# Staging the next block's normalised input in the output tile instead of a shared scratch tile

## The chip, the cores and the metric

The kernel runs on all 8 cores of one Trainium2 chip, four on each of its two dies. Each core works on 4096 of the 2 x 16384 tokens by itself; the cores don't exchange anything and don't wait for each other. The metric is the device time of the slowest core in microseconds (us).

## What is computed

One transformer layer on x of shape (2, 16384, 2048) in float32: an RWKV attention and a feed-forward part with 4-bit weights, each with a layer normalisation ahead of it and one behind it. Cut to what matters:

```python
x = x + _layernorm(_L0_attn_ref(_layernorm(x), ...))
x = x + _layernorm(_L0_ffn_ref(_layernorm(x), ...))

# attention: mix each token with the one before it, project to k, v, r,
# run the WKV recurrence over the tokens, gate with sigmoid(r), project with Wo
k = einsum('btd,ed->bte', x * time_mix_k + last_x * (1 - time_mix_k), Wk)   # v, r alike
return einsum('btd,ed->bte', wkv * sigmoid(r), Wo)

# feed-forward: 4-bit weights with a scale per 64 inputs, 2048 -> 8192 -> 2048, plus LoRA
x2 = relu(x1 @ w_up + b_up + x1 @ w_up_lora_a @ w_up_lora_b)
return x2 @ w_down + b_down + x2 @ w_down_lora_a @ w_down_lora_b
```

## The kernel before

**Order of the work.** A preparation phase turns all weights into transposed bf16 copies in device memory, and a warm-up computes the recurrence's state from the 128 tokens ahead of the core's own. Then a loop runs over 8 blocks of 512 tokens (`TB`), each of 4 tiles of 128 tokens (`TBT`, `TT`). In a block: the mixing and the key, value and receptance projections (L719, one 128x512 matmul for each pair of channel groups) with the WKV recurrence; the output projection (L563); the normalisation and addition of the attention's result (loop L853 to L863) and the normalisation ahead of the feed-forward (loop L865 to L876); the up projection (L911); the down projection (L563, its results copied to OA at L963); and the tail loop L968 to L984, which the change touches.

**The tail loop.** For each tile t of 128 tokens: `ln_stats` (L234 to L260) takes the sums over y, a 128 x 2048 quarter of OA, by two passes on ACT, Identity (L236) and Square (L239), of which only the accumulated sums are used; the full-size outputs go to a tile that nobody reads, here `xn_tok` (`XT` in the code). Small operations on DVE (L242 to L251) and on ACT (L254 Ln, L257 Exp) make mean and 1/std. DVE normalises y in place (L972) and adds it to the residual X (L976). POOL's queue stores X (L979). Then, in all blocks but the last, `xload_ln1(b + 1, t)` prepares the same tile of the next block: SP's queue loads x into X (L660), `ln_stats` runs over it, again with `xn_tok` for the unused outputs; DVE writes the normalised x to `xn_tok` (L666); PE transposes it, 16 times 128 x 128 in four groups (L267), and DVE copies each group from PSUM to XN as bf16 (L271). So one tile's chain goes over ACT, DVE, a store, a load, ACT, DVE, PE and DVE, and then the next tile's begins. Ahead of block 0 `xload_ln1` runs for the four tiles alone, without y.

**What sets the order.** Each engine executes its instructions in the order in which `emit` is called; DMAs are issued in order by the queues of SP and POOL. `emit` also notes, for every key that an instruction names in `r` (reads) and `w` (writes), the last writer and the readers since, and makes the instruction wait for them. All uses of `xn_tok` have the one key `"xn_tok"`. OA has a key for every 512 columns (`okeys(0)` to `okeys(15)`); tile t has the four keys `t * 4` to `t * 4 + 3`. In `ln_stats` the unused output is a write like any other:

```python
p.emit("s", lambda e, a=src_ap, j=junk_ap, cc=c: e.activation(
    out=j, in_=a, func=AF.Identity, accum_out=SSUM[:, cc:cc + 1]),
    r=src_keys, w=list(junk_keys) + ["ssum" + ks])
```

The loop L865 to L876 in the middle of a block uses `xn_tok` in the same way for the normalisation ahead of the feed-forward (L868 writes it, L267 reads it). The loop L853 to L863 ahead of it runs `ln_stats` with `xn_tok`, L857 and L861 on y alone, without a tile of x in between.

Of the kernel before, what the change touches and what calls it, by code (L numbers as in the profile page):

```python
# [100 lines left out]
def build_program(nblocks=NBLK, debug=False):  # L101
    nc = bass.Bass("TRN2", target_bir_lowering=False)
    p = Prog()
# [26 lines left out]
    out = nc.dram_tensor("out", [TC, D], F32, kind="ExternalOutput").ap()  # L130
# [22 lines left out]
    OA, o_off = sb("Oar", [TT, 16 * 512], F32)  # L153
# [3 lines left out]
    XT, _ = sb("xn_tok", [TT, D], F32)  # L157
# [28 lines left out]
    SMEAN, _ = sb("smean0", [TT, 8], F32)  # L186
# [3 lines left out]
    SRSTD, _ = sb("srstd0", [TT, 8], F32)  # L190
# [12 lines left out]
    def xkeys(t):  # L203
        return ["X%d" % (2 * t), "X%d" % (2 * t + 1)]

    def okeys(slot):
        return "O%d" % slot
# [26 lines left out]
    def ln_stats(src_ap, src_keys, junk_ap, junk_keys, c=0):  # L234
        ks = "%d" % c
# [4 lines that stand above are left out]
            out=j, in_=a, func=AF.Square, accum_out=SSQ[:, cc:cc + 1]),  # L240
            r=src_keys, w=list(junk_keys) + ["ssq" + ks])
        p.emit("v", lambda e, cc=c: e.tensor_scalar_mul(  # L242
            SMEAN[:, cc:cc + 1], SSUM[:, cc:cc + 1], 1.0 / D),
            r=["ssum" + ks], w=["smean" + ks])
        p.emit("v", lambda e, cc=c: e.scalar_tensor_tensor(
            SMSQ[:, cc:cc + 1], SSUM[:, cc:cc + 1], 1.0 / (D * D), SSUM[:, cc:cc + 1],
            ALU.mult, ALU.mult), r=["ssum" + ks], w=["smsq" + ks])
        p.emit("v", lambda e, cc=c: e.tensor_scalar(
            out=SVAR[:, cc:cc + 1], in0=SSQ[:, cc:cc + 1], scalar1=1.0 / D, scalar2=EPS,
            op0=ALU.mult, op1=ALU.add), r=["ssq" + ks], w=["svar" + ks])  # L250
        p.emit("v", lambda e, cc=c: e.tensor_sub(  # L251
            SVAR[:, cc:cc + 1], SVAR[:, cc:cc + 1], SMSQ[:, cc:cc + 1]),
            r=["smsq" + ks], w=["svar" + ks])
        p.emit("s", lambda e, cc=c: e.activation(  # L254
            out=SSTD[:, cc:cc + 1], in_=SVAR[:, cc:cc + 1], func=AF.Ln),
            r=["svar" + ks], w=["sstd" + ks])
        p.emit("s", lambda e, cc=c: e.activation(  # L257
            out=SRSTD[:, cc:cc + 1], in_=SSTD[:, cc:cc + 1],
            func=AF.Exp, scale=NEGH[:, 0:1]),
            r=["sstd" + ks, "negh"], w=["srstd" + ks])  # L260

    def transpose_group(src_ap, src_keys, n, dst_ap, dst_keys, dst_eng="v"):
        trap, trkey = nexttr()
        def tfn(e, a=src_ap, nn=n, bk=trap):
            last = None
            for j in range(nn):
                last = e.transpose(bk[:, j * TT:(j + 1) * TT],  # L267
                                   a[:, j * TT:(j + 1) * TT], IDF)
            return last
        p.emit("t", tfn, r=list(src_keys) + ["identf"], w=[trkey])  # L270
        p.emit(dst_eng, lambda e, bk=trap, d=dst_ap, nn=n: e.tensor_copy(  # L271
            d, bk[:, 0:nn * TT].rearrange("p (j c) -> p j c", j=nn)),
            r=[trkey], w=dst_keys)
# [8 lines left out]
           w=["TK0"], dma=True)  # L282
    p.emit("s", lambda e: e.copy(out=ONEB, in_=TK[0][:1, 0:512]),
           r=["TK0"], w=["onebf"])
    p.emit("g", lambda e: e.dma_start(out=onesd, in_=ONEB), r=["onebf"],
           w=["onesd"], dma=True)
    p.emit("y", lambda e: e.dma_start(out=L1E[RK:RK + 1, :], in_=onesd),
           r=["onesd"], w=["l1ones"], dma=True)
    p.emit("y", lambda e: e.dma_start(out=L2E[RK:RK + 1, :], in_=onesd),
           r=["onesd"], w=["l2ones"], dma=True)  # L290

    def cm_load(src, dst_ap, dst_key, post=None):
# [9 lines left out]
        if post:  # L302
# [4 lines left out]
           r=["lamcm"], w=["lamcm"])  # L307
    p.emit("s", lambda e: e.activation(out=LAM, in_=LAM, func=AF.Exp,
                                       scale=NEG1[:, 0:1]),
           r=["lamcm", "neg1"], w=["lamcm"])  # L310
    cm_load(tf_in, UCM, "ucm")
    p.emit("s", lambda e: e.activation(out=UCM, in_=UCM, func=AF.Exp),
           r=["ucm"], w=["ucm"])
# [20 lines left out]
    def lora_b(srcB, srcb, n, dram):  # L334
        for c in range(n // 512):
# [22 lines left out]
           w=["bdnx"], dma=True)  # L358
# [3 lines left out]
           r=xkeys(0), w=xkeys(0), dma=True)  # L362
    xp = X[0:1, 0:D]
    p.emit("v", lambda e: e.reduce_sum(SSUM[0:1, 0:1], xp, axis=AX.X),
           r=xkeys(0), w=["ssum0"])
    p.emit("s", lambda e: e.activation(out=XT[0:1, :], in_=xp, func=AF.Square,
                                       accum_out=SSQ[0:1, 0:1]),
           r=xkeys(0), w=["xn_tok", "ssq0"])
    p.emit("v", lambda e: e.tensor_scalar_mul(SMEAN[0:1, 0:1], SSUM[0:1, 0:1], 1.0 / D),
           r=["ssum0"], w=["smean0"])  # L370
# [4 lines left out]
        out=SVAR[0:1, 0:1], in0=SSQ[0:1, 0:1], scalar1=1.0 / D, scalar2=EPS,  # L375
        op0=ALU.mult, op1=ALU.add), r=["ssq0"], w=["svar0"])
    p.emit("v", lambda e: e.tensor_sub(SVAR[0:1, 0:1], SVAR[0:1, 0:1], SMSQ[0:1, 0:1]),
           r=["smsq0"], w=["svar0"])
# [4 lines left out]
           r=["sstd0", "negh"], w=["srstd0"])  # L383
    p.emit("v", lambda e: e.tensor_scalar(
        out=xp, in0=xp, scalar1=SMEAN[0:1, 0:1], scalar2=SRSTD[0:1, 0:1],
        op0=ALU.subtract, op1=ALU.mult),
        r=xkeys(0) + ["smean0", "srstd0"], w=xkeys(0))
    for g in range(4):
        trap, trkey = nexttr()

        def tfn(e, gg=g, bk=trap):
# [10 lines left out]
            r=[trkey], w=["bcol"])  # L402
# [83 lines left out]
    def wut_dst(rr, cc):  # L486
# [4 lines left out]
        out=TK[1][0:NH, 0:TT], in_=bup_in.rearrange("(s q) -> s q", q=TT)),  # L491
        w=["TK1"], dma=True)
# [3 lines left out]
        r=["TK1", "identf"], w=[trkeyb])  # L496
    p.emit("v", lambda e, bk=trapb: e.tensor_copy(BUPC, bk[:, 0:NH]),
           r=[trkeyb], w=["bupc"])
# [35 lines left out]
    def proj_tokmajor(lhs_fn, lhs_keys_fn, wsrc3d_fn, n_s, banks,  # L534
# [34 lines left out]
        for i, (xfn, xreads) in enumerate(extra_units):  # L569
# [12 lines left out]
           r=xkeys(0), w=xkeys(0), dma=True)  # L582
    ln_stats(X[:, 0:D], xkeys(0), XT, ["xn_tok"], c=0)
    p.emit("v", lambda e: e.tensor_scalar(
        out=XT, in0=X[:, 0:D], scalar1=SMEAN[:, 0:1], scalar2=SRSTD[:, 0:1],
        op0=ALU.subtract, op1=ALU.mult),
        r=xkeys(0) + ["smean0", "srstd0"], w=["xn_tok"])
# [44 lines left out]
    for s in range(ND):  # L632
# [4 lines left out]
               r=[okeys(s)], w=["sc_p"])  # L637
        p.emit("v", lambda e: e.tensor_scalar_mul(
            SC["sc_p"][:, 0:TT], SC["sc_p"][:, 0:TT], VALID[:, 0:1]),
            r=["sc_p", "valid"], w=["sc_p"])  # L640
        p.emit("v", lambda e, a=vap: e.tensor_mul(
            SC["sc_pv"][:, 0:TT], SC["sc_p"][:, 0:TT], a),
            r=["sc_p", "VR%d" % s], w=["sc_pv"])
# [3 lines left out]
            r=["sc_pv", "lamcm"], w=["sc_sa"])  # L647
# [3 lines left out]
            r=["sc_p", "lamcm"], w=["sc_sb"])  # L651
        p.emit("v", lambda e, ss=s: e.tensor_copy(
            CA[:, ss:ss + 1], SC["sc_sa"][:, TT - 1:TT]),
            r=["sc_sa"], w=["carrya"])
        p.emit("v", lambda e, ss=s: e.tensor_copy(
            CB[:, ss:ss + 1], SC["sc_sb"][:, TT - 1:TT]),
            r=["sc_sb"], w=["carryb"])

    def xload_ln1(b, t):
        p.emit("y", lambda e, bb=b, tt_=t: e.dma_start(  # L660
            out=X[:, tt_ * D:(tt_ + 1) * D],
            in_=xin[(bb * TBT + tt_) * TT:(bb * TBT + tt_ + 1) * TT, :]),
            w=xkeys(t), dma=True)
        xap = X[:, t * D:(t + 1) * D]
        ln_stats(xap, xkeys(t), XT, ["xn_tok"], c=t)
        p.emit("v", lambda e, a=xap, cc=t: e.tensor_scalar(  # L666
            out=XT, in0=a, scalar1=SMEAN[:, cc:cc + 1], scalar2=SRSTD[:, cc:cc + 1],
            op0=ALU.subtract, op1=ALU.mult),
            r=xkeys(t) + ["smean%d" % t, "srstd%d" % t], w=["xn_tok"])
        for g in range(4):  # L670
            dst = XN.rearrange("p (s c) -> p s c", s=ND)[:, g * 4:g * 4 + 4,
                                                        t * TT:(t + 1) * TT]
            transpose_group(XT[:, g * 512:(g + 1) * 512], ["xn_tok"], 4,
                            dst, ["XN%d" % (g * 4 + j) for j in range(4)])

    for t in range(TBT):
# [2 lines left out]
    for b in range(nblocks):  # L679
# [116 lines left out]
        def rproj_hook(oc):  # L796
# [37 lines left out]
            r=["XN%d" % s for s in range(ND)], w=["bcol"])  # L834

        wot_r = wot.rearrange("(s q) ee -> q s ee", q=TT)
        for ec in range(NEC):
# [9 lines left out]
            for t in range(TBT):  # L847
                p.emit("s", lambda e, bk=banks[t], tt_=t, e2=ec: e.copy(
                    out=OA[:, (tt_ * 4 + e2) * 512:(tt_ * 4 + e2 + 1) * 512],
                    in_=PB[bk][:]),  # L850
                    r=["PB%d" % banks[t]], w=[okeys(t * 4 + ec)])

        for t in range(TBT):  # L853
# [4 lines left out]
                out=a, in0=a, scalar1=SMEAN[:, cc:cc + 1], scalar2=SRSTD[:, cc:cc + 1],  # L858
                op0=ALU.subtract, op1=ALU.mult),
                r=okl + ["smean%d" % (t + 4), "srstd%d" % (t + 4)], w=okl)  # L860
            p.emit("v", lambda e, a=oap, tt_=t: e.tensor_add(  # L861
                X[:, tt_ * D:(tt_ + 1) * D], X[:, tt_ * D:(tt_ + 1) * D], a),
                r=okl + xkeys(t), w=xkeys(t))  # L863

        for t in range(TBT):  # L865
            xap = X[:, t * D:(t + 1) * D]
# [236 lines left out]
```

How the kernel before makes its waits and increments, by code:

```python
        @block.sync  # L995
        def _(sync):
            eng_holder["y"] = sync
            for waits, fn, sem, inc in p.q["y"]:
                for s2, c2 in waits.items():
                    sync.wait_ge(sems[s2], c2)
                if fn is not None:
                    inst = fn(sync)
                    if inc:
                        inst.then_inc(sems[sem], inc)
# [1 line left out]
        @block.tensor  # L1006
        def _(tensor):
            for waits, fn, sem, inc in p.q["t"]:
                for s2, c2 in waits.items():
                    tensor.wait_ge(sems[s2], c2)
                if fn is not None:
                    inst = fn(tensor)
                    if inc:
                        inst.then_inc(sems[sem], inc)
# [1 line left out]
        @block.vector  # L1016
        def _(vector):
            for waits, fn, sem, inc in p.q["v"]:
                for s2, c2 in waits.items():
                    vector.wait_ge(sems[s2], c2)
                if fn is not None:
                    inst = fn(vector)
                    if inc:
                        inst.then_inc(sems[sem], inc)
# [1 line left out]
        @block.scalar  # L1026
        def _(scalar):
            for waits, fn, sem, inc in p.q["s"]:
                for s2, c2 in waits.items():
                    scalar.wait_ge(sems[s2], c2)
                if fn is not None:
                    inst = fn(scalar)
                    if inc:
                        inst.then_inc(sems[sem], inc)
```

## Time and profile before

| | |
|---|---|
| median of 2 runs | 9980.22 us (9976.68 to 9983.76) |
| profiled execution | 9984.94 us |
| its span on the slowest core, core 4 | 9983.4 us |
| spans of the 8 cores | 9933.1 to 9983.4 us |
| PE busy | 6699.2 us, 67% of the span |
| DVE, ACT, POOL busy | 29%, 20%, 10% |

The profile is one execution, and its page and trace are those of core 4. PE is TensorE's matmul, PEld its loading of weights, DVE VectorE, ACT ScalarE, POOL GpSimd, SP SyncE; L followed by a number is a line of the kernel. In a row of the timeline the first number is the start in us from the beginning of the span, the second the duration; behind the engine and the line stand the operation, output <- inputs, the shapes and, in brackets, how long the engine stood idle ahead of it and what ended that. In the windows a row is a stretch of the span; PEclk is the clock granted to TensorE as a share of its full 2.4 GHz.

### The profile page before, as it was taken

What the parts mean: (1) busy time and instruction counts of PE and PEld (TensorE: products, weight loads), DVE (VectorE), ACT (ScalarE), POOL (GpSimd) and SP (SyncE); (2) the same over time, 40 slices, a digit from 0 to 9 for tenths busy, and PEclk for the clock granted to TensorE, in tenths of its full rate; (3) what the DMA queues carried; (4) which work ended last, traced back from release to release, by engine and by line L of the source; (5) the groups of instructions that cost most, each with busy time, mean ns of one, the idle gap of its engine ahead of it and who ended that gap; (6) DMA issues with size and microseconds to landing.
All of it is one profiled execution on the core that took longest, in us unless ns stands there. A gap on an engine that the chain in (4) does not pass through costs nothing.

```text
span 9983.4 us, 88544 instructions; the slowest of 8 cores (9933.1 to 9983.4 us)
## 1 busy us (share of the span) xinstructions
PE 6699.2 (67%) x30502; PEld 3313.0 (33%) x30502; DVE 2882.7 (29%) x5142; ACT 1978.2 (20%) x2666; POOL 1016.6 (10%) x1037
## 2 busy tenths in 40 slices
PE   1444444679476967498549946794679575966498
PEld 1444443234232433243214422342234232433243
DVE  1444444610262015400450045103610163015401
ACT  2333331220113111310131012201220113111310
POOL 1111110011010101010101000110001010101010
PEclk8666666889788988799779967896889787988799
DMA  3777775345343535153525433443445342535164
GB/s 103 223 227 226 228 226 122 88 97 137 98 106 72 135 103 125 47 135 121 115 59 121 133 95 87 96 140 88 94 89 139 104 106 66 134 110 120 47 132 133
DMA packets 1368930, 1204.28 MB, mean 121 GB/s; under 512 B 1045753, under 2 KB 1212363, under 8 KB 1335601
## 3 DMA queue, kind: packets, MB, share of 16 engines
q1 hardware_dynamic: 1224338, 661.34, 25.9%
q0 software_dynamic: 144160, 537.29, 19.8%
q8 instruction: 259, 4.24, 0.2%
q14 instruction: 173, 1.42, 0.0%
HBM read 1063.91 MB, written 134.57 MB: 120 GB/s over the span
## 4 chain that ended last, share of the span: by engine, by line
PE 59%; DVE 17%; ACT 12%; DMA 7%; issue 4%; DVEq 0%; SPq 0%; ACTq 0%; POOLq 0%; POOL 0%
PE pb L563 21%; PE pb L911 18%; PE pb L719 10%; PE pb L450 4%; ACT xn_tok L239 3%; ACT xn_tok L236 3%; DVE Oar L437 2%; PE pb L267 2%; DMA Xar<-x 2%; ACT Xar L433 2%; DVE scant L754 2%; PE pb L915 2%; DVE scant L758 2%; DMA wut<-Oar 1%; DMA out<-Xar 1%
## 5 line engine op out<-in xcount | busy, mean ns | idle before, releaser
L911 PE MATMUL pb<-XNar,wh 128*128 128x512 bf16 x8192 | 1856.8, 380 | 0.0
L563 PE MATMUL pb<-wh,VRar 128*128 128x512 bf16 x6144 | 1385.4, 389 | 683.2 <-DVE VRar L810 485.7
L719 PE MATMUL pb<-MXar,wh 128*128 128x512 bf16 x4096 | 945.0, 394 | 321.4 <-DVE MXar L694 217.1
L267 PE MATMUL pb<-identf,xn_tok 128*128 128x128 f32 x1040 | 231.3, 415 | 1286.8 <-DVE xn_tok L666 857.8
L563 PEld LDWEIGHTS pb<-wh,VRar 128*128 128x128 bf16 x6144 | 608.6, 100 | 1457.9 <-issue 774.8
L911 PEld LDWEIGHTS pb<-XNar,wh 128*128 128x128 bf16 x8192 | 759.2, 98 | 963.7 <-issue 117.6
L450 PE MATMUL pb<-identf,Oar 128*128 128x128 f32 x2048 | 458.9, 417 | 746.0 <-DVE Oar L437 746.0
L719 PEld LDWEIGHTS pb<-MXar,wh 128*128 128x128 bf16 x4096 | 408.3, 100 | 855.7 <-issue 406.6
L450 PEld LDWEIGHTS pb<-identf,Oar 128*128 128x128 f32 x2048 | 416.7, 225 | 781.0 <-issue 781.0
L267 PEld LDWEIGHTS pb<-identf,xn_tok 128*128 128x128 f32 x1040 | 210.8, 225 | 1309.7 <-issue 1309.7
L942 DVE CAST l2e<-pb 16x512 bf16<-16x512 f32 x8 | 5.4, 679 | 2100.0 <-PE pb L938 2100.0
L963 DVE COPY Oar<-pb 128x512 f32<-128x512 f32 x128 | 79.5, 684 | 1737.3 <-PE pb L953 1737.3
L236 ACT ACTIVATE xn_tok<-Oar 128x2048 f32<-128x2048 f32 x64 | 122.1, 1907 | 2036.8 <-DVE Oar L963 1923.3
L900 POOL DMA_DIRECT2D wh<-wut x256 | 295.0, 1152 | 2244.4 <-PE pb L915 2059.4
L563 PE MATMUL pb<-wh,MXar 128*128 128x512 bf16 x2048 | 447.2, 379 | 0.0
L563 PE MATMUL pb<-wh,scant 128*128 128x512 bf16 x2048 | 447.2, 379 | 0.0
L719 PE MATMUL pb<-VRar,wh 128*128 128x512 bf16 x2048 | 443.3, 379 | 0.0
L460 ACT CAST Oar<-pb 128x512 bf16<-128x512 f32 x384 | 225.1, 586 | 904.8 <-DVE Oar L455 851.2
L455 DVE CAST Oar<-pb 128x512 bf16<-128x512 f32 x384 | 265.6, 692 | 458.5 <-PE pb L450 320.2
L437 DVE SCALAR_TENSOR_TENSOR Oar<-Xar 128x2048 f32<-128x2048 int32 x128 | 293.4, 2292 | 336.7 <-ACT Xar L433 336.7
L545 POOL DMA_DIRECT2D wh<-wdt x256 | 192.4, 752 | 1746.5 <-PE pb L563 1524.1
L925 ACT ACTIVATE VRar<-pb,bupc 128x512 bf16<-128x512 f32 x256 | 176.0, 688 | 910.7 <-PE pb L915 910.7
(148 smaller groups left out, 5861.8 us busy)
## 6 DMA issues: line engine op xcount, KB each, us to landing
wh<-wut SPq DMA_DIRECT2D x256, 512.0 KB
wh<-wut POOLq DMA_DIRECT2D x256, 512.0 KB, 5.6
wh<-wdt SPq DMA_DIRECT2D x256, 512.0 KB
wh<-wdt POOLq DMA_DIRECT2D x256, 512.0 KB, 3.9
Xar<-wupq SPq DMA_DIRECT2D x64, 1024.0 KB
Xar<-wdnq SPq DMA_DIRECT2D x64, 1024.0 KB
wh<-wkt SPq DMA_DIRECT2D x80, 512.0 KB
wh<-wvt SPq DMA_DIRECT2D x80, 512.0 KB
```

What stands on the lines that cost most here:

```text
L236: p.emit("s", lambda e, a=src_ap, j=junk_ap, cc=c: e.activation(out=j, in_=a, func=AF.Identity, accum_out=SSUM[:, cc:cc + 1]), r=src_keys, ...
L239: p.emit("s", lambda e, a=src_ap, j=junk_ap, cc=c: e.activation(out=j, in_=a, func=AF.Square, accum_out=SSQ[:, cc:cc + 1]), r=src_keys, w= ...
L267: last = e.transpose(bk[:, j * TT:(j + 1) * TT], a[:, j * TT:(j + 1) * TT], IDF)
L433: p.emit("s", lambda e, b=psc, d=sx: e.copy(out=d.rearrange("p (a b) -> p a b", a=32), in_=b.unsqueeze(2).broadcast_to([TT, 32, 64])), r=[ ...
L437: p.emit("v", lambda e, b=inb, s2=sx, d=dq: e.scalar_tensor_tensor(d, b, -7.5, s2, ALU.add, ALU.mult), r=ink + sxk, w=dqk)
L450: last = e.transpose(bk[:, j * TT:(j + 1) * TT], d[:, s * TT:(s + 1) * TT], IDF)
L455: p.emit("v", lambda e, gg=g, bk=trap, t=tb: e.tensor_copy(t.rearrange("p (s c) -> p s c", s=ND)[:, gg * 4:gg * 4 + 4, :], bk[:, 0:4 * TT] ...
L460: p.emit("s", lambda e, gg=g, bk=trap, t=tb: e.copy(out=t.rearrange("p (s c) -> p s c", s=ND)[:, gg * 4:gg * 4 + 4, :], in_=bk[:, 0:4 * TT ...
L563: li = e.matmul(PB[banks[t]][:], lhs_fn(ss, t), a, start=ff, stop=ll)
L719: li = e.matmul(PB[bk][:], a[:, s * TT:(s + 1) * TT], rhs_fn(s), start=(s == 0), stop=(s == ND - 1))
L900: lambda e, a=buf, o2=oc: e.dma_start(out=a[:, 0:ND * TT].rearrange("p (s c) -> p s c", s=ND), in_=wut[o2].rearrange("(s q) hh -> q s hh", ...
L911: li = e.matmul(PB[bk][:], a[:, s * TT:(s + 1) * TT], XN[:, s * 512:(s + 1) * 512], start=(s == 0), stop=False)
```

## The change

`xload_ln1` no longer uses `xn_tok`. It takes the quarter of OA that belongs to the same tile t, 2048 columns, as `stage`: the unused outputs of the two statistics passes over x go there, then the normalised x, and the transposes read it from there, each group by the one key of its 512 columns. The statistics of y in the tail loop, and both loops in the middle of a block, go on using `xn_tok`.

```diff
--- before.py
+++ after.py
@@ -662,15 +662,17 @@
             in_=xin[(bb * TBT + tt_) * TT:(bb * TBT + tt_ + 1) * TT, :]),
             w=xkeys(t), dma=True)
         xap = X[:, t * D:(t + 1) * D]
-        ln_stats(xap, xkeys(t), XT, ["xn_tok"], c=t)
-        p.emit("v", lambda e, a=xap, cc=t: e.tensor_scalar(
-            out=XT, in0=a, scalar1=SMEAN[:, cc:cc + 1], scalar2=SRSTD[:, cc:cc + 1],
+        stage = OA[:, t * 4 * 512:(t + 1) * 4 * 512]
+        skeys = [okeys(t * 4 + j) for j in range(4)]
+        ln_stats(xap, xkeys(t), stage, skeys, c=t)
+        p.emit("v", lambda e, a=xap, cc=t, st2=stage: e.tensor_scalar(
+            out=st2, in0=a, scalar1=SMEAN[:, cc:cc + 1], scalar2=SRSTD[:, cc:cc + 1],
             op0=ALU.subtract, op1=ALU.mult),
-            r=xkeys(t) + ["smean%d" % t, "srstd%d" % t], w=["xn_tok"])
+            r=xkeys(t) + ["smean%d" % t, "srstd%d" % t], w=skeys)
         for g in range(4):
             dst = XN.rearrange("p (s c) -> p s c", s=ND)[:, g * 4:g * 4 + 4,
                                                         t * TT:(t + 1) * TT]
-            transpose_group(XT[:, g * 512:(g + 1) * 512], ["xn_tok"], 4,
+            transpose_group(stage[:, g * 512:(g + 1) * 512], [skeys[g]], 4,
                             dst, ["XN%d" % (g * 4 + j) for j in range(4)])
 
     for t in range(TBT):
```

## Rows read from the trace of the kernel before

**Rows 1.** The page, parts 1 and 4.
```profile
PE 6699.2 (67%) x30502; PEld 3313.0 (33%) x30502; DVE 2882.7 (29%) x5142; ACT 1978.2 (20%) x2666; POOL 1016.6 (10%) x1037
...
PE 59%; DVE 17%; ACT 12%; DMA 7%; issue 4%; DVEq 0%; SPq 0%; ACTq 0%; POOLq 0%; POOL 0%
```

**Rows 2.** Windows, core 4: stretch; busy us (count) by engine; clock; DMA share; GB/s.
```profile
4698.00:4861.00 163.00, 20.27 (x77) 14.42 (x76) 62.50 (x128) 36.01 (x48) 6.80 (x8) 0.52 0.26 78
4861.00:4990.00 129.00, 128.70 (x585) 57.86 (x586) 63.79 (x150) 11.08 (x19) 20.75 (x18) 0.98 0.69 146
```

**Rows 3.** By line, L267: duration ns min/median/max; waits in us, times.
```profile
L267 PE MATMUL pb<-identf,xn_tok x1040: 272/421/449, 1508.1 to 9455.2; 128*128 128x128 f32 x174
...
  DVE xn_tok L666: 857.8, 32
  DVE xn_tok L868: 421.3, 32
```

**Rows 4.** By line, L236, its waits in us, times.
```profile
  PE pb L267: 215.8, 40
  DVE XNar L271: 42.3, 8
```

**Rows 5.** Timeline between two blocks: start, us, engine, instruction, idle before.
```profile
4723.40 0.29 ACT L257 ACTIVATE srstd<-sstd,negh 128x1 f32<-128x1 f32 x1
...
4723.80 1.35 DVE L666 TENSOR_SCALAR xn_tok<-Xar,smean,srstd 128x2048 f32<-128x2048 f32 x1 [0.79 <-ACT srstd L257]
...
4725.41 3.65 PE L267 MATMUL pb<-identf,xn_tok 128*128 128x128 f32 x16 [27.33 <-DVE xn_tok L666]
...
4729.15 1.91 ACT L236 ACTIVATE xn_tok<-Oar 128x2048 f32<-128x2048 f32 x1 [5.45 <-PE pb L267]
4729.16 0.69 DVE L271 CAST XNar<-pb 128x512 bf16<-128x512 f32 x1 [0.16 <-PE pb L267]
...
4733.35 0.15 DVE L248 TENSOR_SCALAR svar<-ssq 128x1 f32<-128x1 f32 x1 [1.87 <-ACT xn_tok L239]
```

**Rows 6.** Timeline, the same place at the first and last of 24.
```profile
1643.86 1.43 DVE L271 CAST XNar<-pb 128x512 bf16<-128x512 f32 x2 [0.16 <-PE pb L267]
...
1648.79 0.15 DVE L248 TENSOR_SCALAR svar<-ssq 128x1 f32<-128x1 f32 x1 [1.87 <-ACT xn_tok L239]
...
8989.24 0.69 DVE L271 CAST XNar<-pb 128x512 bf16<-128x512 f32 x1 [0.16 <-PE pb L267]
...
8993.43 0.15 DVE L248 TENSOR_SCALAR svar<-ssq 128x1 f32<-128x1 f32 x1 [1.87 <-ACT xn_tok L239]
```

**Rows 7.** Timeline in the middle of a block, chain of y alone.
```profile
4148.69 2.29 DVE L861 TENSOR_TENSOR Xar<-Xar,Oar 128x2048 f32<-128x2048 f32 x1
4148.84 0.19 ACT L236 ACTIVATION_READ_ACCUMULATOR xn_tok<-Oar 128x1 f32 x1
4149.12 1.91 ACT L239 ACTIVATE xn_tok<-Oar 128x2048 f32<-128x2048 f32 x1
4150.90 0.15 DVE L242 TENSOR_SCALAR smean<-ssum 128x1 f32<-128x1 f32 x1
4150.96 0.15 DVE L245 SCALAR_TENSOR_TENSOR smsq<-ssum 128x1 f32<-128x1 f32 x1
...
4151.23 0.15 DVE L248 TENSOR_SCALAR svar<-ssq 128x1 f32<-128x1 f32 x1
...
4152.03 0.29 ACT L257 ACTIVATE srstd<-sstd,negh 128x1 f32<-128x1 f32 x1
4152.24 1.90 ACT L236 ACTIVATE xn_tok<-Oar 128x2048 f32<-128x2048 f32 x1
```

**Rows 8.** Timeline, from the chain to the key projection.
```profile
4799.90 4.62 POOL L708 DMA_DIRECT2D wh<-wkt  x4
...
4837.22 1.87 PE L719 MATMUL pb<-MXar,wh 128*128 128x512 bf16 x4 [8.79 <-DVE MXar L694]
```

**Rows 9.** By line, L976, duration ns min/median/max.
```profile
L976 DVE TENSOR_TENSOR Xar<-Xar,Oar x32: 2291/2292/2294, 2606.2 to 9974.1; 128x2048 f32<-128x2048 f32 x32
```

## The prediction

> **What bounds the kernel now.** I read the page first. TensorE is busy for 67% of the span, and the chain that ended last runs 59% over PE but also 17% over DVE, 12% over ACT and 7% over DMA [rows 1]: so there are stretches in which the matmuls stand still. The view of windows finds one of them: from 4698 to 4861 us, between the end of one block's down projection and the steady flow of the next block's key projection, PE is busy for 20.27 of 163 us, while in the 129 us after it PE is busy all the time [rows 2]. No engine and no DMA queue is full there (DVE 62.50 us, ACT 36.01 us, DMA share 0.26). It is a chain of single steps, each waiting for the one before, and what is cut from that chain is cut from the time of the core; no other core is waited for.
>
> The view by line says which wait PE names: the transposes at L267 waited 857.8 us in 32 waits for the normalisation at L666, the one that the change edits, and 421.3 us in 32 for its counterpart at L868, which it leaves alone [rows 3]. The same view of L236, the first statistics pass on ACT, shows the wait that the change aims at: 215.8 us in 40 waits for the transposes, and 42.3 us in 8 that the trace books on the copy behind them [rows 4]. That is 258.1 us in 48 waits, 5.38 each. In each chain of four tiles, three passes follow a tile that went through `xn_tok`: 3 x 8 = 24 waits are in the chains of `xload_ln1` (one ahead of block 0, seven between blocks), and 24 in the eight chains of L868.
>
> **The change, step by step.** It adds and removes no instruction. The normalised x tile and the unused outputs of x's two statistics passes go to a quarter of OA instead of `xn_tok`; shapes, types, engines and order are the same. Three things could move.
>
> 1. *The wait of ACT goes.* In the timeline of one of the 24 places [rows 5], ACT's Exp for tile t starts at 4723.40, DVE normalises x at 4723.80, PE transposes from 4725.41 to 4729.06, and only then, at 4729.15, does ACT begin the pass over y of tile t+1, since it writes its unused output to `xn_tok`. After the change `xn_tok` has no reader in this chain, y of tile t+1 has lain in OA since the last column chunk, and ACT can begin behind Exp. How soon is seen in the middle of a block, where such passes follow each other without a tile of x between them: Identity starts 0.21 us after the start of Exp (4152.03 to 4152.24) [rows 7]. That puts it at 4723.61, or 5.5 us sooner. From there ACT's side is ready for L248 after the same 4.20 us as before (4729.15 to 4733.35), at 4727.81.
>
> 2. *What is late next is DVE's queue.* The small operations L242 to L251 on y's sums stand in DVE's program behind the four copies of the transposes of tile t, and these end at 4729.16 + 0.69 = 4729.85 [rows 5], whatever ACT does. The middle of a block shows that DVE does not let them pass: the sum that L242 reads was there at 4148.84 + 0.19 = 4149.03, but L242 started at 4150.90, when the addition L861 ahead of it ended (4148.69 + 2.29 = 4150.98) [rows 7]. So L242 starts 0.08 us before the last copy's end, at 4729.77, and L248 follows it. How long after is not shown for sums that are all there: in [rows 7] L245 starts 0.06 us after L242 (4150.90 to 4150.96), and two such steps give 0.12; L248 came 0.33 us after L242 (4151.23), but there the second sum was itself only just read. That brackets L248 between 4729.89 and 4730.10 against 4733.35 before: 3.46 or 3.25 us sooner. I take the middle, 3.35, since the one row is of the same instruction and the other of one that waits for nothing. Everything behind it (L251, Ln, Exp, L972, L976, store, load) keeps its own length and moves by that.
>
> The Trainium skill speaks here against reading the 5.38 us of the wait as the gain: Perfetto Trace Analysis (section Tensor Engine Instruction) states that ACT, DVE and GpSimd are strict FIFO, unlike PE. By that rule the gain stops at the copies, 3.35 us a place; without it, it would be all of the wait. [rows 7] agree with the rule.
>
> 3. *Nothing is paid for the new place.* ACT's passes over x now write OA of tile t, which L976 of the same tile must have read; but the load of x itself waits for the store that waits for L976, so ACT gets no later start. The key projection that next writes OA begins after the last transposes. In block 0 the tiles of OA held the warm-up keys, which ACT itself read just before. Without that cover a pass would wait at most for L976, 2.29 us [rows 9].
>
> Is the distance the same at all 24 places? From the end of the last copy to L248 it is 3.50 us at the first (1643.86 + 1.43 = 1645.29 to 1648.79) and 3.50 at the last (8989.24 + 0.69 = 8989.93 to 8993.43) [rows 6], and 3.50 in [rows 5]. What is left of it after the change is 0.04 to 0.25, so the saving is the same everywhere, also in block 0, where four x tiles follow each other and no store stands between.
>
> Sum: 24 x 3.35 = 80.4 us; 24 x 3.25 = 78 and 24 x 3.46 = 83 at the bounds. The profiled execution took 9984.94 us (span 9983.4); less 80.4 that is 9904.5. The median of the runs shown is 9980.22, which would give 9899.8. I say 9903.
>
> *Is it given back behind the chain?* The fourth tile has no successor in its chain and gains nothing of its own; it comes earlier by 3 x 3.35 = 10 us. After it come the mixing on DVE and the first matmul of the key projection, at 4837.22, which waited for DVE (L694) and not for its weights. The weights' loads are issued behind the last store and the last x load (POOL's from 4799.90) [rows 8], so they move forward with the chain.
>
> **The rivals.**
>
> *A. The whole wait is gained.* If y's small operations did not stand behind the copies, the gain would be 24 x 5.38 = 129 us: 9856. For it speaks the size of the wait in [rows 4]; against it the order of DVE in [rows 7]. Chance 0.04.
>
> *B. Another wait takes the place of the one removed, or little comes of it.* The candidates are the OA tile and the hand-over to the key projection. If a pass over x had to wait for the OA tile, or the weights came 10 us late in each block, the time would stay near 9985, or lie between that and the forecast. Against: the order of load and L976, and L719's releaser in [rows 8]. Chance 0.07.
>
> *C. The passes get in each other's way, and it is slower.* ACT's two passes over y now run beside L666, the transposes and the copies, where ACT stood still before. The stretch from L666 to the last copy's end is 6.05 us (4723.80 to 4729.85) [rows 5]. Each us by which it grows takes one from the saving; from 3.35 us on (6.05 becoming 9.4) the kernel is slower. If ACT and the others took turns and it doubled, each place would lose 6.05 - 3.35 = 2.7 us: 24 x 2.7 = 65 us, or 10050. Against: the addition L861 took 2.29 us beside ACT's pass L239 [rows 7], and L976, which has ACT idle beside it, 2.292 [rows 9]; the last copy took its 0.69 us beside Identity [rows 5]. Transposes beside an ACT pass are not in these rows, so I don't take it at zero. Chance 0.03.
>
> The Trainium skill bears on C: SBUF — State Buffer (section Who interferes with whom) states that PE and ACT have ports of their own and that the only shared pair is that of DVE and GpSimd. By it the stretch stays 6.05 us; the rows agree for DVE beside ACT, and show nothing for PE.
>
> **The clock.** In the window of the chain the granted clock is 0.52, close to the lower level of 1.2 GHz, and 0.98 in the stretch after it [rows 2]. The change shortens PE's idle time ahead of a transposed tile by some 3 us, and PE is idle for most of this window with or without it; I expect the transposes at the same level. What the first matmuls pay is the same, since what stands between the last transposes and them is not touched.
>
> **How the numbers follow.** The forecast has 0.86, A 0.04, B 0.07, C 0.03. Its own range: the bounds of the sum reach from the median less the larger gain (9980.22 - 83 = 9897) to the profiled execution less the smaller (9984.94 - 78 = 9907). DVE may pay the 0.33 us of [rows 7] for each of the two steps ahead of L248, and not for both; that is 0.33 x 24 = 8 us more: 9915. On the other side, L267's single instructions range from 0.272 to 0.449 us [rows 3]; a tile's 16 may get a little faster where PE stands still for less, and 0.35 us a tile (an estimate, 22 ns an instruction) would be 8 us: 9890. With a few us for the spread of the runs I say 9885 to 9922; A, B and C lie outside, 0.14 together. Two per cent, about what a measurement of this kernel can tell from no change, is 200 us or 8.3 us at each place, more than the whole wait and more than all of rival C: faster by that 0.01, slower 0.01, within 0.98.
>
> **What would show it.** In the profile after: ACT's L236 on y of tiles 1 to 3 starting about 0.2 us after the start of L257 and beside the normalisation, and no longer 5.35 us behind it; L248 0.1 to 0.3 us after the last copy; the distance from one L972 to the next shorter by 3.35 us; of L236's waits for PE and for the copy only the 24 of L868's chain, some 129 us; PE's wait at L267 for the edited line down by about 80 us from 857.8 [rows 3]. The forecast is wrong if L248 follows ACT and not the copies, if the copies or transposes take longer than 0.69 and 3.65 us, or if the first matmul at L719 names a DMA as its releaser.

## The result, and the profile after

Against executions of the kernel before in the same session the changed kernel takes 0.9918 of the time, with a 95% interval of 0.9898 to 0.9937: 0.8% less, and within the 2% that count as no change. The profiled execution took 9889.80 us (span 9888.3 us, core 5; the other cores 9856.1 to 9883.8 us); three more took 9898.79 to 9902.14. The interval times 9980.22 gives 9878 to 9917 us, with 9898 in the middle; the forecast was 9903, between 9885 and 9922. In most executions of this comparison, of both kernels, the cores of one die or of both were granted a lower clock, so that the medians over all runs are 10425.51 us after, outside the range, and 10550.54 us before; the times compared below are of executions and dies to which that did not happen.

The page of after, parts 1 and 4, answers to [rows 1]. The busy times of PE, DVE and ACT are within 7 us of those before (6699.2 for PE), so the gain is idle time that is gone and no work:

```profile
PE 6706.0 (68%) x30502; PEld 3320.4 (34%) x30502; DVE 2878.8 (29%) x5142; ACT 1974.3 (20%) x2666; POOL 1014.1 (10%) x1037
...
PE 61%; DVE 18%; ACT 11%; DMA 5%; issue 4%; DVEq 0%; SPq 0%; ACTq 0%; POOLq 0%; POOL 0%
```

The windows of the same stretch between two blocks, and of the key projection behind it, answer to [rows 2]. The profile after is that of core 5. From the end of the down projection to the steady flow it is 150 us where it was 163 on core 4 (two different cores; below, each core is compared with itself). The engines' work in it is the same to 0.7 us, and the granted clock is 0.54, 0.52 before: near the lower level, 1.2 GHz:

```profile
4658.00:4808.00 150.00, 19.91 (x76) 14.40 (x76) 61.87 (x128) 35.69 (x48) 6.79 (x8) 0.54 0.29 84
...
4808.00:4937.00 129.00, 128.94 (x588) 58.06 (x589) 64.32 (x150) 11.07 (x19) 20.69 (x18) 0.98 0.73 147
```

By line, what the first pass L236 of ACT waits for (us, times), as in [rows 4], on core 5. The 258.1 us in 48 waits for the transposes and their copies are 130.0 us in 24, those of the chain of L870 (L868 before). The 24 of `xload_ln1` are gone:

```profile
  DMA Xar<-x: 438.1, 28
  PE pb L267: 114.2, 21
  DVE XNar L271: 15.8, 3
```

By line, what PE waits for ahead of the transposes L267, as in [rows 3]. To compare one core with itself I take core 1: the first line is of before, the second of after, where the line of the normalisation is L668. 851.1 less 768.7 is 82.4 us, over 24 places 3.43 us each:

```profile
  DVE xn_tok L666: 851.1, 32
```

```profile
  DVE Oar L668: 768.7, 32
```

Where it went is seen in the timeline of after at one of the 24 places, core 5 (start, us, engine, instruction, idle before and its releaser). It answers to [rows 5]:

```profile
4682.97 0.29 ACT L257 ACTIVATE srstd<-sstd,negh 128x1 f32<-128x1 f32 x1
4683.17 1.89 ACT L236 ACTIVATE xn_tok<-Oar 128x2048 f32<-128x2048 f32 x1
4683.37 1.35 DVE L668 TENSOR_SCALAR Oar<-Xar,smean,srstd 128x2048 f32<-128x2048 f32 x1 [0.79 <-ACT srstd L257]
...
4684.98 3.65 PE L267 MATMUL pb<-identf,Oar 128*128 128x128 f32 x16 [27.21 <-DVE Oar L668]
4685.25 1.91 ACT L239 ACTIVATE xn_tok<-Oar 128x2048 f32<-128x2048 f32 x1
...
4688.73 0.69 DVE L271 CAST XNar<-pb 128x512 bf16<-128x512 f32 x1 [0.16 <-PE pb L267]
4689.34 0.14 DVE L242 TENSOR_SCALAR smean<-ssum 128x1 f32<-128x1 f32 x1
4689.40 0.15 DVE L245 SCALAR_TENSOR_TENSOR smsq<-ssum 128x1 f32<-128x1 f32 x1
4689.46 0.15 DVE L248 TENSOR_SCALAR svar<-ssq 128x1 f32<-128x1 f32 x1
...
4690.66 1.35 DVE L974 TENSOR_SCALAR Oar<-Oar,smean,srstd 128x2048 f32<-128x2048 f32 x1 [0.79 <-ACT srstd L257]
```

ACT begins y of the next tile 0.20 us after the start of Exp, ahead of the normalisation of x, and has both sums long before 4689. But DVE reads the first of them only at 4689.34, behind the last copy (4688.73 + 0.69 = 4689.42), and L248 starts at 4689.46: 0.04 us after the copy's end, where it was 3.50. From the start of Exp to L248 it is 6.49 us, and was 9.95 (4723.40 to 4733.35). From one y normalisation to the next (L972 before, L974 after; core 1, the mean of the three in the first chain between blocks) it is 26.39 us, and was 29.68. It is the same at the first and the last of the 24 places, core 5, as in [rows 6]:

```profile
1640.16 0.69 DVE L271 CAST XNar<-pb 128x512 bf16<-128x512 f32 x1 [0.16 <-PE pb L267]
1640.89 0.15 DVE L248 TENSOR_SCALAR svar<-ssq 128x1 f32<-128x1 f32 x1
...
8897.73 0.69 DVE L271 CAST XNar<-pb 128x512 bf16<-128x512 f32 x1 [0.16 <-PE pb L267]
8898.46 0.15 DVE L248 TENSOR_SCALAR svar<-ssq 128x1 f32<-128x1 f32 x1
```

The hand-over to the next block is untouched: the first matmul of the key projection (L721, L719 before) still names DVE, and waits 8.78 us for it, 8.79 in [rows 8]:

```profile
4783.99 1.87 PE L721 MATMUL pb<-MXar,wh 128*128 128x512 bf16 x4 [8.78 <-DVE MXar L696]
```

### The profile page after: what moved, and what is told of

The parts are those of the page before. It is cut to its first block, busy times and chain, and to the rows that moved or that the text cites. A ratio compares the mean times of both kernels' runs of the same rounds, so it can differ in the third digit from the quotient of the medians.

```text
span 9888.3 us, 88532 instructions; the slowest of 8 cores (9856.1 to 9888.3 us)
## 1 busy us (share of the span) xinstructions
PE 6706.0 (68%) x30502; PEld 3320.4 (34%) x30502; DVE 2878.8 (29%) x5142; ACT 1974.3 (20%) x2666; POOL 1014.1 (10%) x1037
## 4 chain that ended last, share of the span: by engine, by line
PE 61%; DVE 18%; ACT 11%; DMA 5%; issue 4%; DVEq 0%; SPq 0%; ACTq 0%; POOLq 0%; POOL 0%
PE pb L563 22%; PE pb L913 18%; PE pb L721 10%; PE pb L450 5%; DVE Oar L437 3%; PE pb L267 2%; ACT Xar L433 2%; DMA Xar<-x 2%; DVE scant L756 2%; PE pb L917 2%; ACT xn_tok L239 2%; DVE scant L760 2%; ACT xn_tok L236 1%; DMA out<-Xar 1%; PE pb L940 1%
## 5 line engine op out<-in xcount | busy, mean ns | idle before, releaser
L721 PE MATMUL pb<-MXar,wh 128*128 128x512 bf16 x4096 | 945.2, 394 | 321.1 <-DVE MXar L696 216.9
L450 PE MATMUL pb<-identf,Oar 128*128 128x128 f32 x2048 | 462.4, 420 | 733.6 <-DVE Oar L437 733.6
L721 PEld LDWEIGHTS pb<-MXar,wh 128*128 128x128 bf16 x4096 | 408.5, 100 | 855.5 <-issue 406.8
L450 PEld LDWEIGHTS pb<-identf,Oar 128*128 128x128 f32 x2048 | 417.9, 226 | 768.2 <-issue 768.2
L267 PE MATMUL pb<-identf,Oar 128*128 128x128 f32 x512 | 114.9, 418 | 767.8 <-DVE Oar L668 767.8
L236 ACT ACTIVATE xn_tok<-Oar 128x2048 f32<-128x2048 f32 x64 | 121.7, 1902 | 1923.3 <-DVE Oar L965 1923.3
L721 PE MATMUL pb<-VRar,wh 128*128 128x512 bf16 x2048 | 443.3, 379 | 0.0
L267 PE MATMUL pb<-identf,xn_tok 128*128 128x128 f32 x528 | 117.5, 416 | 428.6 <-DVE xn_tok L870 420.8
L267 PEld LDWEIGHTS pb<-identf,Oar 128*128 128x128 f32 x512 | 104.3, 226 | 779.3 <-issue 779.3
```

The source lines that it names most:

```text
L267: last = e.transpose(bk[:, j * TT:(j + 1) * TT], a[:, j * TT:(j + 1) * TT], IDF)
L450: last = e.transpose(bk[:, j * TT:(j + 1) * TT], d[:, s * TT:(s + 1) * TT], IDF)
L721: li = e.matmul(PB[bk][:], a[:, s * TT:(s + 1) * TT], rhs_fn(s), start=(s == 0), stop=(s == ND - 1))
```

## The experiments

A kernel's time is here the median span of the four cores of a die, and of these the median over the dies that the section on the result leaves in; differences are against the kernel before in the same session. The changed kernel stands at 9881.7 us by this measure (14 dies, 9866.8 to 9892.0), the one before at 9963.2, 9953.7 and 9957.0 us in the three sessions (7, 5 and 7 dies, each within 15 us). The changed kernel was measured ahead of these sessions; its 9881.7 lies 72 to 82 us under them. A cell with two dies is good to some 10 us.

| kernel | us | against before | dies |
|---|---|---|---|
| the two unused outputs alone | 9941.9 | -21 | 2 |
| the normalised tile alone | 9871.5 | -92 | 2 |
| one quarter of OA for all tiles | 9889.1 | -74 | 2 |
| the change, y's chain ahead of the copies | 9837.2 | -126 | 4 |
| the change, and the same for L870 | 9786.2 | -168 | 2 |
| all y first, then all x | 9520.0 | -434 | 4 |
| the same with the shared tile | 9530.3 | -423 | 2 |
| all y first, and the same for L870 | 9425.6 | -528 | 4 |
| all y first, a key for each store | 9485.3 | -472 | 9 |
| the same with the shared tile | 9534.6 | -422 | 3 |
| all y first, a key for each store, and L870 | 9396.5 | -560 | 5 |

**Which half of the edit does it?** The change moves two things out of `xn_tok`: the unused outputs of the passes over x, and the normalised x. Each alone (diffs are against the changed kernel). The outputs alone:

```diff
-            out=st2, in0=a, scalar1=SMEAN[:, cc:cc + 1], ...
-            r=xkeys(t) + [...], w=skeys)
+            out=XT, in0=a, scalar1=SMEAN[:, cc:cc + 1], ...
+            r=xkeys(t) + [...], w=["xn_tok"])
-            transpose_group(stage[:, g * 512:(g + 1) * 512], [skeys[g]], 4,
+            transpose_group(XT[:, g * 512:(g + 1) * 512], ["xn_tok"], 4,
```

> Only the unused outputs of the two passes over x go to OA; the normalised x goes to the shared scratch tile as before the change. Theory (the wait is for the transposes that read the normalised x out of the tile into which y's pass wants to write): between blocks nothing is gained, since that tile still has its reader; ahead of block 0, where four x tiles follow each other and no y pass writes the scratch, the three waits go: 3 x 3.46 = 10 us. Span about 10 us under that of the kernel before; ACT's first pass keeps 45 of its 48 waits for PE or the copy. Rival (it is ACT's writes of x's unused outputs to a shared tile that serialise): 83 us under the kernel before, as with the whole change.

It gave 21 us, which two dies hardly tell from the 10 of the expectation; L236's waits (core 1) tell it, and are 45, three fewer than before:

```profile
  PE pb L267: 220.8, 41
  DVE XNar L271: 21.3, 4
```

The three that go are those of block 0, where an x tile follows an x tile. The normalised tile alone:

```diff
-        ln_stats(xap, xkeys(t), stage, skeys, c=t)
+        ln_stats(xap, xkeys(t), XT, ["xn_tok"], c=t)
```

> Only the normalised x goes to OA; the unused outputs of the passes over x stay in the shared scratch tile, which nobody then reads in this chain. Theory: the same as the whole change, 83 us under the kernel before, 24 waits of ACT's first pass left, all of the middle of a block. Rival (the unused outputs matter too): between the kernel before and the change.

It gave 92 us, no less than the whole change (72 to 82), and leaves the same 24 waits as the change (core 1):

```profile
  PE pb L267: 114.1, 21
  DVE XNar L271: 15.8, 3
```

So what held ACT was that its unused output was written to the tile which the transposes read. Where that output goes doesn't matter, as long as no transpose reads it.

**Is a tile of its own for each t needed?** One quarter of OA for all four:

```diff
-        stage = OA[:, t * 4 * 512:(t + 1) * 4 * 512]
-        skeys = [okeys(t * 4 + j) for j in range(4)]
+        stage = OA[:, 0:4 * 512]
+        skeys = [okeys(j) for j in range(4)]
```

> All four tiles of x are staged in the first quarter of OA. Theory (what is needed is one tile that y's pass does not write, not four): between blocks as with the change, since the next x comes some 20 us after the transposes: 21 x 3.46 = 73 us under the kernel before; ahead of block 0 x follows x into the same tile and the three waits are back. ACT's first pass has 27 waits for PE or the copy. Rival (each tile needs its own place): little or nothing gained between blocks.

It gave 74 us, and 27 waits are left (core 1):

```profile
  PE pb L267: 129.2, 24
  DVE XNar L271: 16.0, 3
```

Between blocks one stage is as good as four, since the next pass over x waits for its load anyway; the three additional waits are block 0's, where x tiles stand next to each other.

**Was it DVE's order that kept the rest of the wait?** The step on which the forecast of 9903 and rival A's 9856 part. Here the chain of y of the next tile is issued between the normalisation of x and its transposes, so that the copies stand behind it in DVE's program:

```diff
-    def xload_ln1(b, t):
+    def xload(b, t):
...
+    def xnorm(t):
...
+    def xtrans(t):
...
-                xload_ln1(b + 1, t)
+                if t > 0:
+                    xtrans(t - 1)
+                xload(b + 1, t)
+                xnorm(t)
+                if t == TBT - 1:
+                    xtrans(t)
```

> The change, with the statistics, normalisation, addition and store of y of tile t+1 emitted ahead of the transposes and copies of x of tile t. Theory (behind the removed wait it is DVE's order that holds y's small operations, 5.54 us possible, 3.46 had): the other 2.08 us come too, at the 21 places between blocks: 44 us more than the change, 127 us under the kernel before, about 9854; the distance from one y normalisation to the next some 2.1 us less than with the change (26.3). Rival 1 (ACT or the small chain itself holds it, DVE's order does not matter): same as the change, 9898. Rival 2 (the copies now fall in the way of the next tile, or the transposes wait): slower than the change.

It gave 126 us. The timeline of one place (core 1):

```profile
2633.04 0.29 ACT L257 ACTIVATE srstd<-sstd,negh 128x1 f32<-128x1 f32 x1
2633.24 1.90 ACT L236 ACTIVATE xn_tok<-Oar 128x2048 f32<-128x2048 f32 x1
...
2637.43 0.16 DVE L248 TENSOR_SCALAR svar<-ssq 128x1 f32<-128x1 f32 x1 [1.88 <-ACT xn_tok L239]
...
2638.64 1.35 DVE L981 TENSOR_SCALAR Oar<-Oar,smean,srstd 128x2048 f32<-128x2048 f32 x1 [0.79 <-ACT srstd L257]
...
2642.30 1.28 DVE L271 CAST XNar<-pb 128x512 bf16<-128x512 f32 x2
```

L248 now names ACT's pass L239 as its releaser and comes 4.39 us after the start of Exp; in the changed kernel 6.49, before 9.95. The copies come after the addition. So the whole 5.56 us (the 5.45 that ACT stood idle in [rows 5] and 0.1 more) were there to be had, and the order of DVE's program kept 2.10 of them back at each of the 21 places between blocks.

**Does the same edit do the same at the chain that the change leaves alone?** The loop of L870 with the stage in OA:

```diff
-            ln_stats(xap, xkeys(t), XT, ["xn_tok"], c=t)
+            stage = OA[:, t * 4 * 512:(t + 1) * 4 * 512]
+            skeys = [okeys(t * 4 + j) for j in range(4)]
+            ln_stats(xap, xkeys(t), stage, skeys, c=t)
...
-                r=xkeys(t) + ["smean%d" % t, "srstd%d" % t], w=["xn_tok"])
+                r=xkeys(t) + ["smean%d" % t, "srstd%d" % t], w=skeys)
...
-                transpose_group(XT[:, g * 512:(g + 1) * 512], ["xn_tok"], 4,
+                transpose_group(stage[:, g * 512:(g + 1) * 512], [skeys[g]], 4,
```

> The change, and the same staging in the loop in the middle of a block (the normalisation ahead of the feed-forward), which has 3 x 8 = 24 such places. Theory: the same 3.46 us at each, 83 us more than the change, 166 us under the kernel before, about 9815; no wait of ACT's first pass for PE or the copy is left. Rival (there the up projection behind it waits for something else, its weights or the clock of TensorE): less than 40 us more.

It gave 168 us. PE's wait for this line's tile (core 1; the first line is of the changed kernel) fell from 420.9 to 338.1, by 82.8 us, or 3.45 at each of its 24 places, and L236 waits for no transpose any more:

```profile
  DVE xn_tok L870: 420.9, 32
...
  DVE Oar L872: 338.1, 32
```

**What does the order of the tiles cost?** After the change the chain still alternates between y and x, and x must wait for its load, which waits for the store of y: 438.1 us in 28 waits on core 5. Here all four y tiles come first, then the four x tiles:

```diff
-    def xload_ln1(b, t):
+    def xload(b, t):
...
+    def xnorm(t):
...
-                xload_ln1(b + 1, t)
+                xload(b + 1, t)
+        if b + 1 < nblocks:
+            for t in range(TBT):
+                xnorm(t)
```

> The change, with the tail loop cut in two: first y of all four tiles (statistics, addition, store, load of the next x), then the normalisation and transposes of the four x tiles. Theory (the chain between blocks is one of single steps: y's steps of the next tile can lie beside the store and load of this one): a y tile takes 5.2 us as in the middle of a block, an x tile 7.4 us as ahead of block 0; the last normalisation of x comes 54 to 62 us sooner in each of 7 gaps, 380 to 430 us under the change, 9470 to 9520. Rival (four stores, four loads and the first weights now share the DMA engines, and the gap becomes bound by transfers): 9600 or more, with the passes over x waiting for loads.

It gave 434 us against the kernel before. That is 362 under the changed kernel, short of the 380 to 430 that were expected, but far from a gap bound by transfers (9600 or more). L236's waits for loads fell to 137.2 us in 27 (core 1). Its timeline shows what is left: the four y tiles are normalised 5.19 us apart (2585.57, 2590.77, 2595.96, 2601.15), but the third and the fourth store wait for the landing of the store before, and with them the loads:

```profile
2595.15 0.56 POOL L984 DMA_DIRECT2D out<-Xar  x1 [4.66 <-DVE svar L248]
...
2604.40 0.53 POOL L984 DMA_DIRECT2D out<-Xar  x1 [8.69 <-DMA out<-Xar]
...
2610.81 1.91 ACT L236 ACTIVATE Oar<-Xar 128x2048 f32<-128x2048 f32 x1 [4.05 <-DMA Xar<-x]
...
2613.73 0.53 POOL L984 DMA_DIRECT2D out<-Xar  x1 [8.80 <-DMA out<-Xar]
```

The brackets count from POOL's instruction before. The additions of the third and the fourth tile (L981) ended at 2599.70 and 2604.89, so that these stores were issued 4.70 and 8.84 us behind them, where the first two followed 0.62 and 0.64 us behind theirs. All stores carry one key, `outw`, though they write different rows.

**Is the change still worth its 83 us in that order?** The same with the normalised x and the unused outputs back in `xn_tok`:

```diff
-        stage = OA[:, t * 4 * 512:(t + 1) * 4 * 512]
-        skeys = [okeys(t * 4 + j) for j in range(4)]
-        ln_stats(xap, xkeys(t), stage, skeys, c=t)
+        ln_stats(xap, xkeys(t), XT, ["xn_tok"], c=t)
...
-            out=st2, ...
+            out=XT, ...
...
-            transpose_group(stage[:, g * 512:(g + 1) * 512], [skeys[g]], 4,
+            transpose_group(XT[:, g * 512:(g + 1) * 512], ["xn_tok"], 4,
```

> The same cut of the tail loop, but with x through the shared scratch tile as in the kernel before. Theory: x now follows x into one tile, so the same wait stands at 3 places of each of 8 chains, 3.46 us each: 83 us over the run with the staging. Rival (the passes over x wait for their loads anyway, so the shared tile costs little): within 25 us of it.

No: it is only 10 us slower than with the stage, and the theory that the shared tile always costs its 3.46 us fell here. The waits for transposes and copies are there again, 41 of them, but those for loads have fallen (core 4, whose granted clock was 0.817 in this execution), since an x tile that is held up by the tile ahead finds its load landed:

```profile
  PE pb L267: 190.3, 35
  DVE XNar L271: 31.8, 6
  DMA Xar<-x: 49.4, 7
```

PE's wait for the x tiles is the same without the stage (423.3 us, this core) and with it (422.9, core 1 of the run before): the loads, behind their stores, set the pace. The two runs that follow with free stores test that.

**Do the two edits add where they don't meet?** All y first, and the edit of L870:

```diff
-            ln_stats(xap, xkeys(t), XT, ["xn_tok"], c=t)
+            stage = OA[:, t * 4 * 512:(t + 1) * 4 * 512]
+            skeys = [okeys(t * 4 + j) for j in range(4)]
+            ln_stats(xap, xkeys(t), stage, skeys, c=t)
...
+        if b + 1 < nblocks:
+            for t in range(TBT):
+                xnorm(t)
```

> All three: staging in both loops and the tail loop cut in two. Theory: the gains add, since they lie in different stretches: 83 us under the run with the cut tail loop alone, about 9390 to 9440. Rival (the freed time is lost to a common bound such as the weights or the clock): less than half of that.

It is 94 us faster than all y first alone, beside 96 us between the changed kernel and the one with the same edit: they add. Both are some 12 us more than the 82.8 us by which PE's wait fell, and where these are the rows don't show.

**Are the stores' waits false?** All y first with the stage, and a key for each store:

```diff
-                r=xkeys(t), w=["outw"], dma=True)
+                r=xkeys(t), w=["outw%d" % t], dma=True)
```

> The cut tail loop with staging, and each tile's store under a key of its own, so that a store no longer waits for the landing of the one before it. In the run with the cut loop the third and fourth store waited 8.7 and 8.8 us for that, and the pass over the fourth x tile stood 10 us for its load. Theory (these stores hold the loads of x, and the loads hold the passes): the fourth x comes 4 to 8 us sooner in each of 7 gaps, 30 to 56 us under the run with the cut loop, die median about 9465 to 9490 against 9520. Rival (stores, loads and first weights fill the DMA engines anyway): under 15 us.

35 us less than with the common key. The stores now follow y, 5.2 us apart (core 1), and L236's waits for loads are 73.7 us in 21, from 137.2 in 27:

```profile
2583.24 0.56 POOL L984 DMA_DIRECT2D out<-Xar  x1 [4.60 <-DVE svar L248]
...
2588.41 0.53 POOL L984 DMA_DIRECT2D out<-Xar  x1 [4.62 <-DVE svar L248]
...
2593.61 0.53 POOL L984 DMA_DIRECT2D out<-Xar  x1 [4.66 <-DVE svar L248]
```

**Does the shared tile cost again, once the loads come sooner?** The kernel with all y first and the shared tile, and a key for each store (the diff is against that kernel):

```diff
-                r=xkeys(t), w=["outw"], dma=True)
+                r=xkeys(t), w=["outw%d" % t], dma=True)
```

> The same without the staging: x through the shared scratch tile. Theory: the shared tile costs its 3.46 us only where the chain of x tiles is later than the loads; with the loads sooner it costs more than the 10 us that it cost with the cut loop alone, up to 83 us over the run with staging and free stores. Rival (the loads go on covering it): within 15 us of that run.

Yes, 49 us more than with the stage, against 10 under the common key; on core 5, PE's wait for the x tiles is 415.4 us, 382.1 with the stage. Freeing the stores brings the shared version nothing (9530.3 and 9534.6 us), since nearly all its waits are now for the transposes (core 5):

```profile
  PE pb L267: 226.3, 42
  DVE XNar L271: 27.6, 5
  DMA Xar<-x: 8.0, 4
```

**The three together:** the stage at both places, y first, a key for each store:

```diff
-            ln_stats(xap, xkeys(t), XT, ["xn_tok"], c=t)
+            ln_stats(xap, xkeys(t), stage, skeys, c=t)
...
-                r=xkeys(t), w=["outw"], dma=True)
+                r=xkeys(t), w=["outw%d" % t], dma=True)
...
+            for t in range(TBT):
+                xnorm(t)
```

> Staging in both loops, cut tail loop, free stores. Theory: the gain of the free stores adds to the run with the first three (die median 9427): 9370 to 9397. Rival: under 15 us of gain.

9396.5 us, 560 less than before (5.6%), and 29 less than the same with the common key, where 35 came above: near the edge of what was expected. Its fastest execution took 9411.21 us, beside 9980.67 for the fastest of the kernel before in that session. It beats both kernels.

## Why the prediction was right in its mechanism, and wrong in its range

*The step that failed: "a few us for the spread of the runs".* The sum set out from two executions of the kernel before, 9976.68 and 9983.76 us, and the profiled one, took the granted clock from two stretches of that one profile, and had no term for a lower clock over a whole execution. Over eleven executions the changed kernel took 9889.80 to 11001.05 us, and their median, 10425.51, lies 500 us above the range of 9885 to 9922; ten of the kernel before took 9975.01 to 10868.10. With a mean granted clock of 0.83 a die of the changed kernel took 9866.8 to 9892.0 us, with 0.80 down to 0.73 it took 10136 to 10993. One trace has both, that of the kernel with the shared tile and a key for each store: core 1 (clock 0.802, first line) and core 5 (0.841).

```profile
PE 7103.0 (72%) x30502; PEld 3400.8 (34%) x30502; DVE 2883.5 (29%) x5142; ACT 1975.8 (20%) x2666; POOL 1018.4 (10%) x1037
```

```profile
PE 6688.3 (70%) x30502; PEld 3306.2 (35%) x30502; DVE 2881.7 (30%) x5142; ACT 1975.1 (21%) x2666; POOL 1018.9 (11%) x1037
```

PE is busy for 415 us more with the same matmuls, in a span that is 408 us longer (9929.3 and 9521.7), while the transposes' waits for the x tiles are 425.7 and 415.4 us: there the time went to the matmuls and not to the chain of the forecast. Among executions at the clock of the profile the sum holds, as the next points show.

*What bounds the kernel.* Held. Busy times hardly changed, a chain of single steps became shorter, and the time fell by as much. Between the first x tile's and the last x tile's normalisation, core by core, it is 82.8 to 99.0 us shorter, in the middle 84. Core 4, slowest before, shows 99.0; there L236's waits for loads are also 11.5 us less (445.5 and 434.0), which the forecast had no term for.

*Step 1, ACT starts sooner.* Held: 0.20 us after the start of Exp, where 0.21 was forecast. 24 waits are gone and 24 left, 130.0 us where 129 was forecast. Moving the outputs or the normalised tile alone showed that the second is what frees ACT between blocks.

*Step 2, DVE's program is next.* Held, and this was the step that decided the size. With the copies behind y's chain the saving became 126 us, rival A's size; with them ahead it stayed at some 83. By the rule of the Trainium skill cited there (Perfetto Trace Analysis, section Tensor Engine Instruction: DVE works strictly in order) L242 cannot pass the copies; the trace of after agrees, with the first sum there at 4684.97 + 0.19 = 4685.16 and L242 at 4689.34. The term of this sum that was off, by little, is the start of L248 behind the last copy: 0.15 us was taken, the middle of 0.04 and 0.25; measured is 0.04. L242, L245 and L248, which all have their inputs, start 0.06 us apart. So it is 3.46 us at a place and 83 us in sum, and not 3.35 and 80.4: the upper bound of the sum, not its middle. 9980.22 less 83 is 9897, beside 9898 by the measured ratio. Neither of the two terms that widened the range to 9890 and 9915 came: the transposes still take 3.65 us, and no step took 0.33.

*Step 3, nothing is paid for the place in OA.* Held: even one quarter for all four tiles, with the reuse much closer, brought back no waits but the three of block 0 (it is 7 us over the changed kernel, which two dies hardly tell from nothing), and L721 still waits for DVE.

*The rivals.* A was wrong as the change stands, and right about what lies behind it. B: no other wait came, and all of the gain reached the end. C: from the start of L668 to the end of the last copy it is 6.05 us (4683.37 to 4689.42), the same as before, and the transposes take 3.65 us beside ACT's passes. That was the gap in the rows of before: the trace now agrees for PE, too, with the Trainium skill's SBUF — State Buffer (section Who interferes with whom).

*The clock in the chain.* Held: 0.54 in the stretch of the chain and 0.98 behind it, beside 0.52 and 0.98 before.

What the runs leave open: why a die is granted the lower clock in one execution and not in another, and, in the order with y first, how the remaining 73.7 us of waits for loads divide between the stores ahead of them and other traffic.

## What to carry to other kernels

Here a wait was worth no more than the distance to the next thing in the way: 5.38 us of ACT's wait gave 3.46, since the engine that reads the result had its own queue to work off first, and the rest came only when that queue was reordered. An output that nobody reads still orders the engines when it shares a tile with one that is read, and so does one name for stores to different places. What such a false order costs depends on what else holds up the same step: the shared tile cost 83 us in one order of the tiles, 10 in another, and 49 once that order's loads came sooner. And a range for a time needs more than two executions behind it: here eleven spread over 1111 us, against a gain of 83.

## What the hardware showed that was not expected

Small DVE operations on 128 x 1 whose inputs are there start 0.06 us apart (4689.34, 4689.40, 4689.46), though each is listed with 0.14 to 0.15 us; where one needs the result of the one before, it starts 0.26 us after it (L248 at 4689.46, L251 at 4689.72). And a store of one tile (1 MB) that runs beside other transfers took long to land: in the run with all y first, issued at 2595.15, it released the next one at 2604.40, 9.25 us later, with the DMA engines 0.72 busy in that time. The store before it, issued at 2589.93, had released its successor by 2595.15, 5.22 us later, with the DMA engines 0.49 busy.
